# A metaformer layer on one core: what stands at the ends of its stages is placed anew

## Chip, core and metric

One NeuronCore of a Trainium2 chip runs the whole program in one launch. The metric is the device time in microseconds. Engines: PE (TensorE, matrix products), DVE (VectorE), ACT (ScalarE), POOL (GpSimd), and SP (SyncE), which here only issues DMAs. The on-chip memories are SBUF (128 partitions) and PSUM (eight banks of 512 floats a partition, called `bank[0]` to `bank[7]` here).

## What is computed

The input is two images of 512 channels and 64 x 64 places, that is 2 x 4096 tokens. In short:

```
x = x + mamba(norm_channels(x))        # in_proj 512 -> 2048, 4-tap causal convolution, silu,
                                       # x_proj -> (dt, B, C), delta = softplus(dt @ dt_w + dt_b)
                                       # h = exp(delta*A)*h + (delta*u)*B ; y = sum_n(h*C) + u*D
                                       # out = (y * silu(z)) @ out_proj       (16 states, 1024 channels)
t = tokens(x)
t = t + moe(layernorm(t))              # 8 experts, top 2; each expert keeps its best
                                       # int(1.2 * 8192 / 8) = 1228 tokens; 512 -> 2048 gelu -> 512
```

All of it is float32. The experts' products are made of two rounded parts of each operand (`hi` and `lo`), three matrix products for one.

## The kernel before

Four stages, each ended by a barrier of all engines (`barrier`): A, projection and convolution; B, the scan; C, the routing; D, the experts. Each engine has its own instruction order, written out by hand; engines meet at semaphores (`wait_ge`), and a waiting instruction holds up all that stands behind it on its engine. No planner moves anything.

**Stage B** goes over 16 time steps `q` of 256 tokens, two images `b`, and 8 units `c` of 128 channels, each unit in two halves `h` of 8 states. For a unit POOL makes `du = delta * u` (`input_u`), DVE moves it to PSUM (`move_du`), multiplies it by B (`inputs`) and runs the recurrence (`scan`) on decays that ACT makes as eight exponentials a half (`decays`). POOL multiplies the states by C (`times_c`), PE sums over states (`sums`), ACT copies (`copy_yT`), PE turns back (`turn_back`), and DVE gates (`gate`). The output projection, token normalisation, transposes and router logits of a group (`q`, `b`) are done during later groups.

`delta` is a softplus, computed for a whole group in two halves `i` of four units: PE multiplies (`dt_product`), ACT makes relu, abs, the exponential and a line (`relu_abs`, `exp_line`), then ACT and POOL take turns: ACT makes three quadratics in the one buffer `sp_q` (`square`), POOL multiplies each onto `sp_l` and adds the relu at the end (`log_step`, five steps; lines 578, 585, 590). In the loop this is spread over the previous group; for the first group it stands ahead of everything, half 0, then half 1, then `input_u(0,0,0)` (lines 649 to 652).

SP loads at the start of B, in this order: `out_w` (2 MB), the dt weights, `A_log`, `D_skip`, gate weights, dt of both images, then B and C of image 0 as 12 broadcast loads in turn (line 431), then u and z of unit 0 and so on (line 439). One semaphore counts all seven weight loads; ACT, PE and DVE wait for it.

At the end of B, PE does `turn_back` of the last unit, transposes and logits of the last group of image 0, then the last `out_product`, 128 tokens at a time in the single bank `misc_ps`, with ACT's `copy_x1` between; statistics, normalisation, transposes and logits of image 1 follow.

**Stage C** on DVE: a softmax, then the rank of each expert (lines 1542 to 1545: seven shifts, three small operations each), then 15 rounds of a search for each expert's threshold (from line 1562): candidates, comparison (1567), counting reduction (1569), the sum over partitions on PE (line 1210), condition, gain, product with `bits`, new threshold, and last the shift of `bits` (1583). Meanwhile ACT rounds the first expert's weights (`round_w`) and POOL subtracts, chunk by chunk as soon as each is rounded (lines 677 to 683, eight operations of 128x2048).

## Time and profile before

| | |
|---|---|
| Median of 3 runs | 6914.42 us (6912.19 to 6920.11) |
| Profiled execution | 6913.23 us |
| its span | 6911.5 us |
| Busy in the span | PE 5140.1, DVE 5023.2, ACT 3634.7, POOL 3594.1 us |
| Chain that ended last | PE 28%, issue 19%, DVE 18%, POOL 17% |
| Granted clock of TensorE, mean | 0.847 of full speed |

Busy time is summed over the whole span, over four stages with different limits, so no engine stands out. The chain follows the last instruction back to what released it, step by step.

### The profile page before, as it was taken

The numbers are of one execution on the slowest core, as the hardware profiler recorded it, in microseconds if no ns is written. First come the engines' busy times: TensorE is split into PE (matmuls) and PEld (weight loads), VectorE is DVE, ScalarE is ACT, GpSimd is POOL, SyncE is SP. The second block draws the span as 40 slices with busy tenths as digits, with TensorE's granted clock in tenths as the row PEclk, the third lists the DMA queues.
The fourth block names the chain that finished last, engine by engine and source line by source line (L and its number), as shares of the span: only waits on it lengthen the run. The fifth ranks groups of instructions, "written<-read, shape, count | busy, mean of one in ns | idle before, by whom it ended". The sixth has DMA issues, their size and how long they took to land.

```text
span 6911.5 us, 81954 instructions
## 1 busy us (share of the span) xinstructions
PE 5140.1 (74%) x27178; PEld 4223.1 (61%) x27178; DVE 5023.2 (73%) x4107; ACT 3634.7 (53%) x7638; POOL 3594.1 (52%) x1671
## 2 busy tenths in 40 slices
PE   6999974666666656576656566665189999999999
PEld 5666653455545554555445445554078898889888
DVE  5666648999999999999999999997843223322332
ACT  3333336767676767777777777773013333333332
POOL 1111117888888888888888888885201111111111
PEclk9999986777787778777877777777599999999999
DMA  2222232222222222222222222221102112211220
GB/s 88 94 93 87 93 111 51 67 68 67 69 69 68 70 63 71 63 73 64 73 64 70 60 75 63 75 63 43 43 19 70 46 48 75 73 45 48 75 70 7
DMA packets 385307, 454.72 MB, mean 66 GB/s; under 512 B 30387, under 2 KB 312115, under 8 KB 384530
## 3 DMA queue, kind: packets, MB, share of 16 engines
q1 hardware_dynamic: 364946, 414.84, 21.0%
q0 software_dynamic: 20096, 36.68, 2.8%
q8 instruction: 126, 2.06, 0.1%
q14 instruction: 139, 1.14, 0.1%
HBM read 332.12 MB, written 122.88 MB: 66 GB/s over the span
## 4 chain that ended last, share of the span: by engine, by line
PE 28%; issue 19%; DVE 18%; POOL 17%; DMA 1%; POOLq 0%; DVEq 0%; SPq 0%; ACT 0%; ACTq 0%
POOL buffer L570 9%; DVE banks L1421 8%; DVE buffer L1432 6%; PE banks L1276 4%; PE banks L1258 4%; PE banks L1277 4%; PE banks L1278 4%; PE banks L1260 4%; PE banks L1259 4%; POOL buffer L585 3%; POOL buffer L562 2%; DMA buffer<-z_d 1%; POOL buffer L578 1%; POOL buffer L590 1%; POOL buffer L623 1%
## 5 line engine op out<-in xcount | busy, mean ns | idle before, releaser
L570 POOL TENSOR_TENSOR buffer<-buffer 128x2048 f32<-128x2048 f32 x512 | 2135.8, 4173 | 427.3 <-ACT buffer L858 407.5
L1432 DVE TENSOR_TENSOR_SCAN buffer<-buffer,banks 128x2056 f32<-128x2056 f32 x512 | 2268.6, 4431 | 30.1 <-DVE banks L1421 6.2
L866 ACT ACTIVATE buffer<-buffer 128x256 f32<-128x256 f32 x4096 | 1685.2, 495 | 3.2 <-issue 2.6
L1103 PE MATMUL banks<-buffer 128*128 128x128 f32 x8192 | 1372.6, 340 | 101.6 <-POOL buffer L570 101.0
L1103 PEld LDWEIGHTS banks<-buffer 128*128 128x128 f32 x8192 | 1296.4, 182 | 176.4 <-POOL buffer L570 121.0
L1421 DVE TENSOR_TENSOR banks<-banks,buffer 128x2048 f32<-128x2048 f32 x512 | 1174.8, 2295 | 0.3 <-issue 0.2
L1115 PE MATMUL banks<-buffer 128*128 128x128 f32 x512 | 161.3, 414 | 1196.3 <-DVE buffer L1443 1191.8
L715 POOL DMA_INDIRECT out_dram<-buffer x80 | 130.4, 1630 | 1584.0 <-DVE buffer L1737 1213.1
L980 ACT ACTIVATE buffer<-banks,buffer 128x256 f32<-128x256 f32 (+1 forms) x640 | 296.2, 465 | 1198.5 <-PE banks L1260 1198.4
L1115 PEld LDWEIGHTS banks<-buffer 128*128 128x128 f32 x512 | 69.0, 189 | 1314.2 <-DVE buffer L1443 1250.8
L1258 PE MATMUL banks<-buffer 128*128 128x256 f32 (+1 forms) x2560 | 713.9, 279 | 3.9 <-issue 2.4
L1260 PE MATMUL banks<-buffer 128*128 128x256 f32 (+1 forms) x2560 | 713.3, 279 | 0.0
L1259 PE MATMUL banks<-buffer 128*128 128x256 f32 (+1 forms) x2560 | 712.6, 278 | 0.0
L1713 DVE TENSOR_TENSOR buffer<-buffer 128x512 fp32r<-128x512 f32 (+1 forms) x320 | 215.2, 673 | 654.9 <-ACT buffer L984 654.9
L1276 PE MATMUL banks<-buffer 128*128 128x512 f32 (+1 forms) x1280 | 508.4, 397 | 0.0
L1278 PE MATMUL banks<-buffer 128*128 128x512 f32 (+1 forms) x1280 | 505.1, 395 | 0.0
L1277 PE MATMUL banks<-buffer 128*128 128x512 f32 (+1 forms) x1280 | 505.0, 395 | 0.0
L1733 DVE TENSOR_TENSOR buffer<-banks,buffer 128x512 f32<-128x512 f32 x80 | 55.2, 690 | 610.9 <-PE banks L1278 610.9
L1258 PEld LDWEIGHTS banks<-buffer 128*128 128x128 f32 x2560 | 483.7, 189 | 6.5 <-issue 2.6
L1259 PEld LDWEIGHTS banks<-buffer 128*128 128x128 f32 x2560 | 483.7, 189 | 1.7
L1260 PEld LDWEIGHTS banks<-buffer 128*128 128x128 f32 x2560 | 484.4, 189 | 0.0
L531 POOL TENSOR_TENSOR buffer<-buffer 128x1024 f32<-128x1024 f32 x32 | 76.9, 2402 | 767.3 <-PE banks L1037 329.4
(199 smaller groups left out, 9123.5 us busy)
## 6 DMA issues: line engine op xcount, KB each, us to landing
buffer<-xdbl_d SPq DMA_DIRECT2D x256, 384.0 KB, 7.0
buffer<-in_w SPq DMA_DIRECT2D x64, 1024.0 KB, 7.6
z_d<-buffer SPq DMA_DIRECT2D x32, 1024.0 KB, 6.2
u_d<-buffer SPq DMA_DIRECT2D x32, 1024.0 KB, 6.0
buffer<-xdbl_d SPq DMA_DIRECT2D x128, 256.0 KB, 4.6
buffer<-u_d SPq DMA_DIRECT2D x256, 128.0 KB, 2.1
buffer<-z_d SPq DMA_DIRECT2D x256, 128.0 KB, 2.1
buffer<-in_x SPq DMA_DIRECT2D x32, 512.0 KB, 4.6
```

The source lines that it names most:

```text
L570: pool.tensor_tensor(hv, hv, Crep[b][:, h * HN:(h + 1) * HN, :], ALU.mult)\
L866: ins = act.activation(seg(dA[h])[:, n, 1:SEG], delta[b][:, c, :], ACT.Exp, scale=A_neg[:, c * NS + h * HN + n:c * NS + h * HN + n + 1])
L980: act.activation(h_lo[:, h, 0:n], up_ps[h % 3][:, 0:n], ACT.Gelu, bias=b1_s[:, h:h + 1]).then_inc(sem("D_gelu"), 1)
L1103: ins = pe.matmul(yT_ps[:, a * P:(a + 1) * P], seg(hb[(2 * c + h) % 4])[:, k, 1 + a * P:1 + (a + 1) * P], ident, start=False, stop=(h == 1 ...
L1258: pe.matmul(o, hi, x_hi_r[xb][:, kk, 0:n], start=(kk == 0), stop=False)
L1259: pe.matmul(o, hi, x_lo_r[xb][:, kk, 0:n], start=False, stop=False)
L1260: ins = pe.matmul(o, lo, x_hi_r[xb][:, kk, 0:n], start=False, stop=(kk == KD - 1))
L1276: pe.matmul(ps, hi, w2_hi_r[:, h, :], start=(h == 0), stop=False)
L1277: pe.matmul(ps, hi, w2_lo_r[:, h, :], start=False, stop=False)
L1278: ins = pe.matmul(ps, lo, w2_hi_r[:, h, :], start=False, stop=(h == HM - 1))
L1421: dve.tensor_tensor(dbu[:, :, 1:SEG], du_ps.rearrange("p (o t) -> p o t", o=1).broadcast_to([P, HN, TC]), Brep[b][:, h * HN:(h + 1) * HN, ...
L1432: dve.tensor_tensor_scan(hb[(2 * c + h) % 4], dA[h], banks[:, 0:HN * SEG], 0.0, ALU.mult, ALU.add)\
```

## The change

- SP's loads at the start of B: dt weights and dt of image 0 first, then B of image 0, the small weights, C, and `out_w` last, just ahead of u and z. B and C have semaphores of their own, and so have the dt weights, `A_log` and `out_w`; each engine waits for what it uses.
- First group: POOL makes `du` of unit 0 between the halves of the softplus; ACT makes the decays of unit 0 (both halves) behind squares 0 and 1 of half 1, in place of their turn in the loop.
- End of B: the last projection goes to `bank[0]` and `bank[1]`; six of its eight products for 128 tokens come before, and for the next 128 right after, the last `turn_back`; transposes and logits of image 0 come behind the projection, on ACT and DVE too.
- C: POOL's subtractions are cut to 16 of 128x1024. Each waits also for the comparison of a routing round, the first for round 1, and so on, the last two both for round 15. In a round DVE copies `bits[:, 0:NE]` to `gain_bits` and shifts `bits` behind the reduction, before it waits for PE's sum; the shift at the end of the round goes.

```
@@ -405,31 +406,28 @@
             barrier(sp)
 
 
-            s_w = sem("B_weights_loaded")
-            sp.dma_start(out_w, out_wT.rearrange("(c p) m -> p c m", p=P)).then_inc(s_w, 16)
+            s_w = sem("B_dt_weights_loaded")
             sp.dma_start(dt_w[0:R, :], dt_wT).then_inc(s_w, 16)
             sp.dma_start(dt_w[R:R + 1, :], dt_b).then_inc(s_w, 16)
-            sp.dma_start(A_neg, A_log).then_inc(s_w, 16)
-            sp.dma_start(dsk, D_skip).then_inc(s_w, 16)
-            sp.dma_start(gate_w, gate_wT.rearrange("(k p) e -> p k e", p=P)).then_inc(s_w, 16)
-            sp.dma_start(gate_bb, gate_b.broadcast_to([P, NE])).then_inc(s_w, 16)
+            sp.dma_start(A_neg, A_log).then_inc(sem("B_A_loaded"), 16)
 
             def load_dt(q, b):
 
                 at_least(sp, sem("B_dt_multiplied"), 4 * (2 * q + b - 1))
                 sp.dma_start(dtT[b][0:R, :], xdbl_d[0:R, tok(q, b)]).then_inc(sem(f"B_dt_loaded{b}"), 16)
 
-            def load_bc(q, b, piece):
+            def load_bc(q, b, piece, which="bc"):
 
                 n = NB * CI * q + CI * b
                 if piece == 0:
                     at_least(sp, sem("B_scanned"), 2 * (n - CI))
                     at_least(sp, sem("B_c_multiplied"), 2 * (n - CI))
                 n0, n1 = BC_EDGES[piece:piece + 2]
-                for rep, r0 in ((Brep, R), (Crep, R + NS)):
+                for name in which:
+                    rep, r0 = {"b": (Brep, R), "c": (Crep, R + NS)}[name]
                     src = xdbl_d[r0 + n0:r0 + n1, tok(q, b)].rearrange("(a n) t -> a n t", a=1)
                     sp.dma_start(rep[b][:, n0:n1, :], src.broadcast_to([P, n1 - n0, TC]))\
-                        .then_inc(sem(f"B_bc_loaded{b}"), 16)
+                        .then_inc(sem(f"B_{name}_loaded{b}"), 16)
 
             def load_unit(q, b, c):
@@ -467,10 +465,17 @@
                     if c >= BC_FIRST and not last:
                         load_bc(*after(q, b), c - BC_FIRST)
 
-            for b in range(NB):
-                load_dt(0, b)
-            for piece in range(BC_PIECES):
-                load_bc(0, 0, piece)
+            load_dt(0, 0)
+            for which in ("b", "c"):
+                for piece in range(BC_PIECES):
+                    load_bc(0, 0, piece, which)
+                if which == "b":
+                    load_dt(0, 1)
+                    s_w = sem("B_weights_loaded")
+                    sp.dma_start(dsk, D_skip).then_inc(s_w, 16)
+                    sp.dma_start(gate_w, gate_wT.rearrange("(k p) e -> p k e", p=P)).then_inc(s_w, 16)
+                    sp.dma_start(gate_bb, gate_b.broadcast_to([P, NE])).then_inc(s_w, 16)
+            sp.dma_start(out_w, out_wT.rearrange("(c p) m -> p c m", p=P)).then_inc(sem("B_out_w_loaded"), 16)
             for b in range(NB):
                 group_b(0, b, b == 0, False)
@@ -646,10 +651,11 @@
                             if s in POOL_NORM:
                                 normalise(*before(q, b), POOL_NORM.index(s))
 
-            for i in range(2):
-                for k in range(LOG_STEPS):
-                    log_step(0, 0, i, k)
+            for k in range(LOG_STEPS):
+                log_step(0, 0, 0, k)
             input_u(0, 0, 0)
+            for k in range(LOG_STEPS):
+                log_step(0, 0, 1, k)
             for b in range(NB):
                 group_b(0, b, b == 0, False)
@@ -674,13 +680,16 @@
             pool.wait_ge(sem("C_seg"), 1)
             pool.memset(seg0[:, :, 0], 0.0).then_inc(sem("C_tables"), 1)
 
-            for which in (1, 2):
-                for ch in range(CH):
-                    pool.wait_ge(sem(f"D_w{which}_rounded"), ch + 1)
-                    lo = w_chunk(which, w_lo[which], ch)
-                    pool.tensor_tensor(w_chunk(which, w_lo_r[which], ch), lo,
-                                       w_chunk(which, w_hi_r[which], ch).bitcast(F32), ALU.subtract)\
-                        .then_inc(sem(f"D_w{which}_split"), 1)
+            ROUNDS = 15
+            for piece in range(4 * CH):
+                which, ch, half = 1 + piece // (2 * CH), piece // 2 % CH, piece % 2
+                pool.wait_ge(sem("C_hit"), min(piece + 1, ROUNDS))
+                pool.wait_ge(sem(f"D_w{which}_rounded"), ch + 1)
+                rows = slice(2 * half, 2 * half + 2)
+                ins = pool.tensor_tensor(w_chunk(which, w_lo_r[which], ch)[:, rows, :], w_chunk(which, w_lo[which], ch)[:, rows, :],
+                                         w_chunk(which, w_hi_r[which], ch)[:, rows, :].bitcast(F32), ALU.subtract)
+                if half == 1:
+                    ins.then_inc(sem(f"D_w{which}_split"), 1)
             last_token = pool.alloc_register("last_token")
             pool.reg_mov(last_token, T - 1)
@@ -906,7 +915,8 @@
                             keep_state(q, b, c - 1, h)
                         elif not first:
                             keep_state(*before(q, b), CI - 1, h)
-                        decays(q, b, c, h)
+                        if not first or c > 0:
+                            decays(q, b, c, h)
                         if h == 0:
                             if c >= 2:
@@ -930,12 +940,16 @@
                         if not first_pair(q) and s in ACT_TNT:
                             copy_tnT(q - 1, b, ACT_TNT.index(s))
 
+            squares = len(LOG_SQUARES)
             for i in range(2):
                 for a in range(2):
                     relu_abs(0, 0, 2 * i + a)
                 exp_line(0, 0, i)
-                for k in range(len(LOG_SQUARES)):
+                for k in range(squares):
                     square(0, 0, i, k)
+                    if i == 1 and k < squares - 1:
+                        decays(0, 0, 0, k)
+            act.wait_ge(sem("B_weights_loaded"), 48)
             for b in range(NB):
                 group_b(0, b, b == 0, False)
@@ -948,10 +962,10 @@
             for c in (CI - 2, CI - 1):
                 copy_yT(STEPS - 1, 1, c)
             for a in range(TT):
-                copy_tnT(STEPS - 1, 0, a)
-            for a in range(TT):
-                copy_x1(STEPS - 1, 1, a)
+                copy_x1(STEPS - 1, 1, a, bank[a])
+            copy_tnT(STEPS - 1, 0, 0)
             token_rstd(STEPS - 1, 1)
+            copy_tnT(STEPS - 1, 0, 1)
             for a in range(TT):
                 copy_tnT(STEPS - 1, 1, a)
@@ -1182,6 +1196,8 @@
 
             for r in range(4):
                 dt_product(0, 0, r)
+            pe.wait_ge(sem("B_weights_loaded"), 48)
+            pe.wait_ge(sem("B_out_w_loaded"), 16)
             for b in range(NB):
                 group_b(0, b, b == 0, False)
@@ -1189,19 +1205,26 @@
                     group_b(q, b, False, False)
             for b in range(NB):
                 group_b(STEPS - 1, b, False, b == 1)
+            def last_out(a, c0, c1):
+
+                for c in range(c0, c1):
+                    pe.matmul(bank[a], yg[1][c][:, a * P:(a + 1) * P], out_w[:, c, :], start=(c == 0), stop=False)
+
+            pe.wait_ge(sem("B_scanned"), 2 * CI * NB * STEPS)
+            pe.wait_ge(sem("B_gated"), CI * NB * STEPS - 2)
+            last_out(0, 0, CI - 2)
             turn_back(STEPS - 1, 1, CI - 1)
+            last_out(1, 0, CI - 2)
             pe.wait_ge(sem("B_gated"), CI * NB * STEPS)
+            pe.wait_ge(sem("B_xt_loaded"), 16 * NB * STEPS)
             for a in range(TT):
-                transpose_tn(STEPS - 1, 0, a)
-                pe.wait_ge(sem("B_logits_kept"), TT * (2 * STEPS - 2) + a)
-                logit(STEPS - 1, 0, a)
-            for a in range(TT):
-                for part in range(OUT_PARTS):
-                    out_product(STEPS - 1, 1, a, part)
-            for a in range(TT):
-                transpose_tn(STEPS - 1, 1, a)
-                pe.wait_ge(sem("B_logits_kept"), TT * (2 * STEPS - 1) + a)
-                logit(STEPS - 1, 1, a)
+                last_out(a, CI - 2, CI)
+                pe.matmul(bank[a], ident, x1[:, a, :], start=False, stop=True).then_inc(sem("B_out_done"), 1)
+            for b in range(NB):
+                for a in range(TT):
+                    transpose_tn(STEPS - 1, b, a)
+                    pe.wait_ge(sem("B_logits_kept"), TT * (2 * STEPS - 2 + b) + a)
+                    logit(STEPS - 1, b, a)
             barrier(pe)
 
@@ -1501,10 +1524,10 @@
             for c in (CI - 2, CI - 1):
                 gate(STEPS - 1, 1, c)
             for a in range(TT):
-                keep_logits(STEPS - 1, 0, a)
-            for a in range(TT):
                 statistics(STEPS - 1, 1, a)
             aggregate(STEPS - 1, 1)
+            for a in range(TT):
+                keep_logits(STEPS - 1, 0, a)
             for a in range(TT):
                 keep_logits(STEPS - 1, 1, a)
@@ -1568,6 +1591,9 @@
                 dve.wait_ge(sem("C_hit"), i + 1)
                 dve.tensor_reduce(cnt.rearrange("p (t e) -> p t e", e=NE), hits_v, AX_X, ALU.add)\
                     .then_inc(sem("C_counted"), 1)
+                dve.tensor_copy(gain_bits, bits[:, 0:NE]).then_inc(sem("C_bits_kept"), 1)
+                dve.wait_ge(sem("C_bits_kept"), i + 1)
+                dve.tensor_scalar(bits, bits, 2, None, ALU.logical_shift_right).then_inc(sem("C_bits_done"), 1)
                 dve.wait_ge(sem("C_total"), i + 1)
                 dve.tensor_scalar(cond, bank[0][:, 0:TRY * NE], float(CAP), None, ALU.is_ge).then_inc(sem("C_cond"), 1)
                 dve.wait_ge(sem("C_cond"), i + 1)
@@ -1576,11 +1602,10 @@
                     .then_inc(sem("C_gain"), 1)
                 dve.wait_ge(sem("C_gain"), i + 1)
 
-                dve.tensor_tensor(gain_i, gain, bits[:, 0:NE], ALU.mult).then_inc(sem("C_gain_bits"), 1)
+                dve.tensor_tensor(gain_i, gain, gain_bits, ALU.mult).then_inc(sem("C_gain_bits"), 1)
                 dve.wait_ge(sem("C_gain_bits"), i + 1)
                 dve.tensor_tensor(thr, thr, gain_i, ALU.bitwise_or).then_inc(sem("C_thr"), 1)
                 dve.wait_ge(sem("C_thr"), i + 1)
-                dve.tensor_scalar(bits, bits, 2, None, ALU.logical_shift_right).then_inc(sem("C_bits_done"), 1)
                 dve.wait_ge(sem("C_bits_done"), i + 1)
 
             link(dve.tensor_tensor(gtm, wm, over_j(thr.bitcast(F32)), ALU.is_gt))
```

Of the cuts: `times_c` and `inputs` wait for the C and B semaphores (16 x 6 a group); `copy_x1` takes the bank as an argument; ACT and PE wait at the start for `A_log` and for the dt weights alone.

## Rows read from the trace of the kernel before

**Rows 1.** Busy time by stretch: us, engines (instructions), PEclk, DMA share, GB/s

```profile
1000.00:1056.00 56.00, 8.26 (x16) 4.65 (x16) 0.92 (x16) 29.46 (x41) 23.88 (x11) 0.52 0.67 165
...
1056.00:4787.00 3731.00, 2330.97 (x11510) 1888.47 (x11510) 3670.93 (x2228) 2642.50 (x6032) 3179.37 (x1387) 0.76 0.25 66
...
5068.00:6911.00 1843.00, 1823.99 (x11840) 1630.84 (x11840) 547.43 (x939) 591.23 (x1017) 218.84 (x160) 1.00 0.20 54
```

**Rows 2.** Timeline of SP's queue, 1005 to 1033: start, us, line, operation

```profile
1005.77 23.06 SPq L431 DMA_DIRECT2D buffer<-xdbl_d  x12
...
1030.79 2.42 SPq L439 DMA_DIRECT2D buffer<-z_d  x1
```

**Rows 3.** DMA of line 439 at 1030.8 (z of unit 0), issue to landing

```profile
DMA to landing us min/median/max: 7.5/7.5/7.5
```

**Rows 4.** Timeline of ACT, first seam, with idle time before and its releaser

```profile
1010.97 1.28 ACT L816 ACT_TABLE_LOAD   x1 [13.92 <-DMA buffer<-in_gate_b]
...
1048.30 1.15 ACT L850 ACTIVATE buffer<-buffer 128x1024 f32<-128x1024 f32 x1 [2.52 <-POOL buffer L585]
...
1050.54 6.47 ACT L866 ACTIVATE buffer<-buffer 128x256 f32<-128x256 f32 x16
```

**Rows 5.** Timeline of POOL, first seam

```profile
1038.66 2.35 POOL L578 TENSOR_TENSOR buffer<-buffer 128x1024 f32<-128x1024 f32 x1 [1.66 <-ACT buffer L842]
...
1053.19 2.35 POOL L590 TENSOR_TENSOR buffer<-buffer 128x1024 f32<-128x1024 f32 x1
```

**Rows 6.** Timeline of DVE, first seam

```profile
1056.36 0.43 DVE L1406 TENSOR_TENSOR banks<-banks,buffer 128x256 f32<-128x256 f32 x1 [55.31 <-POOL buffer L562]
...
1059.21 4.43 DVE L1432 TENSOR_TENSOR_SCAN buffer<-buffer,banks 128x2056 f32<-128x2056 f32 x1
...
1073.33 4.43 DVE L1432 TENSOR_TENSOR_SCAN buffer<-buffer,banks 128x2056 f32<-128x2056 f32 x1
```

**Rows 7.** Timeline of PE, second seam

```profile
4791.73 1.97 PE L1103 MATMUL banks<-buffer 128*128 128x128 f32 x16 [0.16 <-POOL buffer L570]
...
4801.14 8.66 PE L1131 MATMUL banks<-buffer 128*128 128x512 f32 x16
...
4811.35 7.13 PE L1131 MATMUL banks<-buffer 128*128 128x512 f32 x16 [0.69 <-ACT buffer L887]
...
4825.39 1.11 PE L1145 MATMUL banks<-buffer 128*128 128x128 f32 x4 [6.05 <-POOL buffer L625]
```

**Rows 8.** Timeline of DVE, second seam, last instruction

```profile
4832.74 0.17 DVE L1464 TENSOR_TENSOR buffer<-banks,buffer 128x8 f32<-128x8 f32 x1 [3.41 <-PE banks L1152]
```

**Rows 9.** Timeline of DVE, ranking in the routing stage

```profile
4840.54 0.56 DVE L1544 TENSOR_TENSOR buffer<-buffer 128x384 f32<-128x384 f32 x1
...
4841.13 4.75 DVE L1545 TENSOR_TENSOR buffer<-buffer 128x384 f32<-128x384 f32 x1
...
4873.99 4.53 DVE L1543 TENSOR_TENSOR buffer<-buffer 128x192 f32<-128x192 f32 x1
```

**Rows 10.** Timeline of POOL, routing stage

```profile
4840.57 37.74 POOL L681 TENSOR_TENSOR buffer<-buffer 128x2048 fp32r<-128x2048 f32 x8 [5.40 <-ACT buffer L962]
```

**Rows 11.** Timeline of DVE, first routing round

```profile
4885.73 1.75 DVE L1569 TENSOR_REDUCE buffer<-buffer 128x24 f32<-128x1536 f32 x1
...
4888.19 0.18 DVE L1572 TENSOR_SCALAR buffer<-banks 128x24 f32<-128x24 f32 x1 [0.71 <-PE banks L1210]
...
4889.61 0.18 DVE L1563 TENSOR_TENSOR buffer<-buffer 128x24 int32<-128x24 int32 x1 [0.41 <-DVE buffer L1583]
```

**Rows 12.** Lines 1451 and 1346, each by itself: duration ns min/median/max

```profile
L1451 DVE BATCH_NORM_STATS2 buffer<-buffer x64: 680/682/694, 1231.2 to 4820.0; 128x6 f32<-128x512 f32 x64
...
L1346 DVE TENSOR_SCALAR buffer<-buffer x96: 539/542/2624, 209.1 to 882.1; 128x512 f32<-128x512 f32 x96
```

**Rows 13.** DVE groups between 1060 and 4787: busy us, mean ns, idle before

```profile
L1432 DVE TENSOR_TENSOR_SCAN buffer<-buffer,banks 128x2056 f32<-128x2056 f32 x512 | 2268.6, 4431 | 30.1 <-DVE banks L1421 6.2 <-PE banks L1103 0.4
```

More of the change, by code:

```diff
@@ L288, in metaformer_layer @@
         gain_i = arena.take(NE).bitcast(I32)
+        gain_bits = arena.take(NE).bitcast(I32)
         need = arena.take(NE)
@@ L566, in times_c @@
                 if c == 0 and h == 0:
-                    pool.wait_ge(sem(f"B_bc_loaded{b}"), 32 * BC_PIECES * (q + 1))
+                    pool.wait_ge(sem(f"B_c_loaded{b}"), 16 * BC_PIECES * (q + 1))
                 pool.wait_ge(sem("B_state_kept"), m + 1)
@@ L812, in _ @@
             barrier(act)
-            act.wait_ge(sem("B_weights_loaded"), 112)
+            act.wait_ge(sem("B_A_loaded"), 16)
             nc.scalar.preload_act_table_set("natural_log_exp_and_others")
@@ L882, in copy_yT, with copy_x1 @@
                 act.activation(yT, yT_ps[:, 0:TT * P], ACT.Copy).then_inc(sem("B_yT_copied"), 1)
-            def copy_x1(q, b, a):
+            def copy_x1(q, b, a, out_ps=misc_ps):
                 act.wait_ge(sem("B_out_done"), TT * (2 * q + b) + a + 1)
-                act.activation(x1[:, a, :], misc_ps, ACT.Copy).then_inc(sem("B_x1_copied"), 1)
+                act.activation(x1[:, a, :], out_ps, ACT.Copy).then_inc(sem("B_x1_copied"), 1)
             def token_rstd(q, b):
@@ L1070, in _ @@
             barrier(pe)
-            pe.wait_ge(sem("B_weights_loaded"), 112)
+            pe.wait_ge(sem("B_dt_weights_loaded"), 32)
             pe.wait_ge(sem("B_set_up"), B_CONSTANTS)
@@ L1397, in _ @@
                 dve.memset(seg(t)[:, :, 0], 0.0).then_inc(sem("B_set_up"), 1)
-            dve.wait_ge(sem("B_weights_loaded"), 112)
+            dve.wait_ge(sem("B_weights_loaded"), 48)
             dve.wait_ge(sem("B_set_up"), B_CONSTANTS)
@@ L1413, in inputs @@
                 if c == 0 and h == 0:
-                    dve.wait_ge(sem(f"B_bc_loaded{b}"), 32 * BC_PIECES * (q + 1))
+                    dve.wait_ge(sem(f"B_b_loaded{b}"), 16 * BC_PIECES * (q + 1))
                 at_least(dve, sem("B_scanned"), m)
```

## The prediction

> **What bounds the kernel now.** I read the table of stretches first [rows 1]. It gives projection and convolution (0 to 1000 us), scan (1056 to 4787), routing (4833 to 5068) and experts (5068 to 6911), with seams between the first three. In the scan VectorE (DVE) is busy 3670.9 of 3731 us, in the experts TensorE (PE) 1824.0 of 1843 us at a granted clock of 1.00, that is 2.4 GHz. The change touches neither loop. In the first seam DVE is busy 0.92 of 56 us. So I went on to the timelines of the seams and of the routing, and read in each which wait ends last.
>
> The sum is made against the profiled execution: 6913.23 us around a span of 6911.5, 1.2 below the median of 6914.42.
>
> **1. Load order and first softplus.** The first VectorE work of the scan needs `du` of unit 0, which GpSimd (POOL) makes only after both halves of the first softplus. The first step of half 1 starts at 1038.66, its last addition runs 1053.19 to 1055.54 [rows 5]. DVE's move of `du` follows at 1056.36, the first scan at 1059.21, the third (first of unit 1) at 1073.33 [rows 6].
>
> After the change POOL makes `du` of unit 0 between the halves. Scans one and two need that, B, and the decays that ACT now makes among its squares. Scan three needs `du` of unit 1, which still stands behind half 1 in POOL's order. So what counts is when half 1 ends. Two things move it:
> - POOL's instruction for `du` waits for u and z of unit 0, and all of half 1 is queued behind it. These two loads stand behind everything else: the twelve B and C loads take SP 23.06 us, z is issued at 1030.79 [rows 2] and lands 7.5 us later [rows 3], at 1038.3. The new order puts `out_w` (2 MB) between C and u, but the bytes ahead of u and z are the same, so I keep 1038.3. PE and ACT no longer wait for `out_w`: ACT sat 13.92 us until 1010.97 for the last of the weights [rows 4] and should start 4 to 7 us sooner, but this hides behind z. `du` takes 0.7, to 1039.1: half 1 starts 0.4 later than before.
> - ACT's decays. Sixteen take 6.47 us [rows 4], eight 3.25. The first eight follow square 0, early enough. Square 1 ended 2.52 before 1048.30 [rows 4], now at 1046.2; the second eight last from there to 1049.5, while POOL's multiplication ends at 1048.7. That is when square 2 would have started: 0.8 on the path.
>
> Half 1 then ends at 1055.5 + 0.4 + 0.8 = 1056.7, `du` of unit 1 at 1057.4. From there to the scan it takes 0.1 and, from DVE's move on, 1059.21 - 1056.36 = 2.85 us: scan three starts at 1060.35 instead of 1073.33, **13.0 us** gained. (Scan one, at 1042, and two, at 1049.6, fit ahead of it.) POOL's products by C start only at 1057.4, two at once, 8.3 us; `du` of unit 2 is ready at 1066.5 and DVE asks for it at 1071.7. Bounds: without the wait for z the limit is ACT, some 7 us sooner, and the gain is 20; with z 5 us later (two thirds more than its 7.5) it is 8.
>
> **2. Last output projection.** PE's last sums end at 4793.7; then come transposes and logits of the other image, and only at 4801.14 the projection: 8.66 us for the first 128 tokens and, after ACT has emptied the one bank, 7.13 from 4811.35 for the second, eight products each [rows 7]. With the closing product it ends at 4819.34, where PE sits idle for 6.05 us until the first normalised tile [rows 7]; DVE's last logits end at 4832.91 [rows 8]. After the change there are two banks, and six of eight products of each half don't wait for the last gates. 18 products at 7.13 / 8 = 0.89 are 16.0, the turning back 0.4, and of the 1.5 that the first half pays for a lower clock I take 0.6: from 4793.7 this ends at 4810.7, 8.6 earlier. The displaced transposes and logits, at most the 7.4 us between sums and projection, fall into the 6.05 us of idle time. The closing ones find a busier PE than before, so perhaps a higher clock. I take **9.0 us**; bounds 7 (the displaced ones stick out) and 10.
>
> **3. Ranks without the weight split.** Seven loops of three small two-input operations rank the experts. One with 384 columns takes 0.56 us; the next of the same shape takes 4.75, and so on through eight of them to one of 192 columns with 4.53 [rows 9]. They stand exactly while POOL does its eight subtractions of 128x2048, 37.74 us in one piece [rows 10]: each DVE operation waits for one of POOL's. The eight sum to 37.15 us; free they take 0.56 (384 columns), 3 x 0.49 (320), 3 x 0.43 (256) and 0.36 (192), on the line through the free ones: 3.67. With POOL held back until the first round, **33.5 us** go. Nobody in this stage waits for the split, only the barrier behind it. I see no bound much lower, except that the wait moves to part 4.
>
> The Trainium skill, page "SBUF — State Buffer", section "SBUF: two separate sides", says that VectorE and GpSimd share one port pair, and that the loser blocks for the winner's whole instruction where VectorE has two SBUF inputs or a two-port mode. The trace agrees, with 4.6 against 0.43 us. By that rule the pieces placed in the rounds are not free either: see next.
>
> **4. The rounds.** The comparison of the first round ends 0.03 before the reduction behind it, at 4885.70 [rows 11]. The piece of split (128x1024) starts 0.08 after that end and lasts 2.35, as POOL's other operations of that size [rows 5], to 4888.13. The reduction (4885.73 to 4887.48) reads one input; the nearest operation beside a busy POOL is the scan's BATCH_NORM_STATS2, never above 0.694 us [rows 12], so I leave it free. Then come the new copy and the moved shift. Alone they fit into the 0.71 us that DVE waits for PE's sum [rows 11]. But the first stage's TENSOR_SCALAR, also with one SBUF input, takes 0.542 at the median and up to 2.624 [rows 12]: that kind does wait for POOL. Copy and shift, 0.18 each and 0.04 between, then end at 4888.55, and the next step starts at 4888.59 instead of 4888.19: +0.40. The shift gone from the tail gives back 0.20. Net +0.20 in each of 15 rounds: **+3.0**. In the last round two pieces stand together, and the second blocks shift or gain: **+2.4**. Bounds: neither blocked, -3.0 and 0; every operation beside a piece blocked, +29.
>
> Sum: -13.0 - 9.0 - 33.5 + 5.4 = -50.1, so 6913.2 - 50.1 = **6863 us**.
>
> **Rivals.**
> - A, copy and shift are not held by POOL. For it: they are tiny, and PE's sum covers them. Against: TENSOR_SCALAR's row. The rounds cost 6.0 less: 6857.
> - B, the reduction shares the port too. It starts 0.05 ahead of POOL's piece, which then runs 4887.5 to 4889.85; copy and shift end at 4890.3, 1.7 more per round, 26 in all: 6889. Against it: BATCH_NORM_STATS2.
> - C, the ranks are slow for a reason other than POOL. The free one of the same shape speaks against it: 6896.
> - D, slower than before: POOL enters the scan two products late and never gets back. It is busy 3179 of 3731 us [rows 1]. If in each of the 32 groups DVE waited once for a 2.35 us step of the logarithm queued ahead of a `du`, that is 75 us: 6938. It decides above 50.1 / 32 = 1.6 us a group. Against it: POOL has 552 us of idle time to recover 8.3 in, and DVE's idle time before all the scans is only 30.1 us [rows 13].
>
> **How the numbers follow.** Forecast 0.62, with its own range 6857 to 6870; A 0.17; B 0.07; C 0.03; D 0.03; the rest, 0.08, for parts 1 and 2 giving little (z late, projection at the low clock), 6872 to 6882. The range 6852 to 6879 leaves out B, C, D and some of the rest, under 2 in 10. A difference of 0.2%, 14 us, is about what can be told from no change. Faster 0.95, same 0.02, slower 0.03 (D).
>
> **What would show it.** Right: scan three 13 us nearer to the end of the first stage, with POOL's first `du` 38 us after the seam's first load; the projection over 17 us after the last sums; no ranking operation above 0.7 us; rounds of 6.1 us, copy and shift together over 0.8. Wrong: rounds of 5.7 (A) or 7.8 (B), ranks still at 4.6 (C), DVE idle ahead of the scans far over 30 us (D), POOL's first `du` 5 us sooner or later.

## The result and the profile after

The changed kernel takes 6875.86 us (median of 4 runs, 6873.73 to 6887.89), the kernel before 6917.26 on the same chip (4 runs, 6912.19 to 6923.59): a ratio of 0.9943, 95% interval 0.9926 to 0.9961. The forecast was 6863, with a range of 6852 to 6879. The profiled execution took 6877.6 us around a span of 6875.8, 35.7 less than the span before. (The medians are 41.4 apart: the profiled execution before was 4 us faster than the median of these four, the one after 1.7 slower.) This is where the 35.7 us came from, in small differences that sum to 35.8 after rounding:

```
                                            forecast   measured
projection and convolution (no edit there)      0        +1.6
1 start of the scan stage                     -13.0      +7.3
2 last output projection                       -9.0     -10.0
3 ranks                                       -33.5     -33.5
4 rounds (14 periods, then the last one)       +5.4      -0.1
everything behind the rounds                    0        -1.1
sum                                           -50.1     -35.8
```

Parts 2 to 4 together gave 6.5 us more than forecast. Part 1 lost 7.3 us where 13 were to be gained, a miss of 20 us that the other parts in part made good: the median is 13 above the forecast. The miss in part 1 is what the experiments are about.

The two stretches on both sides of the seam, as in [rows 1] (us, then busy time and instructions of PE, PEld, DVE, ACT and POOL, the granted clock, the DMA share, GB/s):

```profile
1001.00:1061.00 60.00, 8.26 (x16) 4.66 (x16) 1.06 (x16) 22.69 (x31) 12.32 (x6) 0.50 0.69 131
1061.00:4796.00 3735.00, 2326.66 (x11510) 1884.72 (x11510) 3671.24 (x2228) 2649.14 (x6041) 3191.03 (x1392) 0.76 0.27 66
```

The seam is 60 us long instead of 56, and the DMA queues move 131 GB/s in it instead of 165. Behind it the scan is what it was. VectorE's idle time ahead of its scans, 30.1 us in [rows 13], is now (group of the scan instruction, the last figures being the idle time and what ended it):

```profile
L1455 DVE TENSOR_TENSOR_SCAN buffer<-buffer,banks 128x2056 f32<-128x2056 f32 x512 | 2269.0, 4432 | 30.6 <-DVE banks L1444 6.4 <-ACT buffer L875 0.6 <-PE banks L1117 0.2
```

So rival D, a GpSimd that never catches up, did not come.

**Part 1.** SP's queue in the seam, start and duration in us, to be held against [rows 2]:

```profile
1003.13 9.84 SPq L429 DMA_DIRECT2D buffer<-xdbl_d  x6
1013.01 2.52 SPq L417 DMA_DIRECT2D buffer<-xdbl_d  x1
1015.57 2.60 SPq L475 DMA_DIRECT2D buffer<-in_D_skip  x1
...
1023.61 12.35 SPq L429 DMA_DIRECT2D buffer<-xdbl_d  x6
1036.00 2.93 SPq L478 DMA_DIRECT2D buffer<-in_out_wT  x1
1038.97 6.74 SPq L437 DMA_DIRECT2D buffer<-u_d  x1
1045.76 2.55 SPq L437 DMA_DIRECT2D buffer<-z_d  x1
```

POOL in the same stretch; in brackets its idle time before the instruction, and what ended it:

```profile
1028.12 2.34 POOL L595 TENSOR_TENSOR buffer<-buffer 128x1024 f32<-128x1024 f32 x1
1060.39 0.72 POOL L567 TENSOR_TENSOR buffer<-buffer 128x256 f32<-128x256 f32 x1 [29.93 <-DMA buffer<-z_d]
1061.07 2.35 POOL L583 TENSOR_TENSOR buffer<-buffer 128x1024 f32<-128x1024 f32 x1
...
1078.49 0.72 POOL L567 TENSOR_TENSOR buffer<-buffer 128x256 f32<-128x256 f32 x1
```

And DVE's first and third scan, as in [rows 6]:

```profile
1064.10 4.44 DVE L1455 TENSOR_TENSOR_SCAN buffer<-buffer,banks 128x2056 f32<-128x2056 f32 x1
...
1082.10 4.44 DVE L1455 TENSOR_TENSOR_SCAN buffer<-buffer,banks 128x2056 f32<-128x2056 f32 x1
```

Half 0 of the softplus was done at 1030.5, and then POOL stood for 29.93 us for z of unit 0. SP issued z at 1045.76 instead of 1030.79, and it took 14.5 us to land instead of 7.5. The remaining chain is what the prediction drew: POOL's `du` at 1060.39, all of half 1 behind it, `du` of unit 1 at 1078.49, the scan 3.6 later. It only starts 22 us later than forecast, 1.6 of which come from the stage before.

From here on the seam is measured from SP's first load in it, because the stage before ends at a different time in each execution, though its code is the same everywhere: that load goes out at 999.84 in the profile of before, at 1001.47 in that of after, and anywhere from 997.9 to 1005.3 in the experiments. On this measure POOL's first `du` starts at 58.9 us, the third scan at 80.6 (before: 73.5), and the last scan of the stage at 3790.2 (before: 3782.9). The 7.1 us lost at the third scan are all still there at the last.

**Part 2.** PE in the second seam, as in [rows 7]:

```profile
4800.68 1.97 PE L1117 MATMUL banks<-buffer 128*128 128x128 f32 x16 [0.18 <-POOL buffer L575]
4802.48 5.32 PE L1211 MATMUL banks<-buffer 128*128 128x512 f32 x12
...
4817.30 1.02 PE L1222 MATMUL banks<-buffer 128*128 128x512 f32 x2
...
4824.36 1.11 PE L1159 MATMUL banks<-buffer 128*128 128x128 f32 x4 [1.45 <-POOL buffer L630]
```

The projection ends 15.7 us after the last sums (forecast: 17), with a granted clock of 1.00 all through it, where the kernel before had 0.82 in the first 9 us of its projection (4801 to 4810). The idle time before the first normalised tile is 1.45 instead of 6.05. From the sums' end to DVE's last logits it was 39.2 us and is 29.2.

**Parts 3 and 4.** DVE in the ranking and the first round, as in [rows 9] and [rows 11]:

```profile
4839.51 0.56 DVE L1567 TENSOR_TENSOR buffer<-buffer 128x384 f32<-128x384 f32 x1
...
4844.44 0.36 DVE L1568 TENSOR_TENSOR buffer<-buffer 128x192 f32<-128x192 f32 x1
...
4849.21 0.18 DVE L1586 TENSOR_TENSOR buffer<-buffer 128x24 int32<-128x24 int32 x1 [0.20 <-DVE buffer L1577]
...
4851.22 1.75 DVE L1592 TENSOR_REDUCE buffer<-buffer 128x24 f32<-128x1536 f32 x1
4852.89 0.76 DVE L1594 COPY buffer<-buffer 128x8 int32<-128x8 int32 x1
4853.69 0.18 DVE L1596 TENSOR_SCALAR buffer<-buffer 128x24 int32<-128x24 int32 x1
4853.77 0.18 DVE L1598 TENSOR_SCALAR buffer<-banks 128x24 f32<-128x24 f32 x1
...
4854.97 0.18 DVE L1586 TENSOR_TENSOR buffer<-buffer 128x24 int32<-128x24 int32 x1 [0.41 <-DVE buffer L1607]
...
4933.90 2.27 DVE L1596 TENSOR_SCALAR buffer<-buffer 128x24 int32<-128x24 int32 x1
```

and POOL's piece of the split in that round:

```profile
4851.27 2.35 POOL L689 TENSOR_TENSOR buffer<-buffer 128x1024 fp32r<-128x1024 f32 x1 [17.13 <-DVE buffer L1590]
```

No ranking operation is above 0.62 us any more, and the time from DVE's first instruction of the routing stage to the first round falls from 50.67 to 17.18 us. The first round takes 5.76 us instead of 5.89, and the mean of the 14 periods between the starts of the 15 rounds is 5.73 instead of 5.88. POOL's piece stands beside the whole reduction and does not lengthen it: 1.75 before, 1.75 after. The 8-column copy behind it takes 0.76 instead of the 0.16 that it takes alone (below), and ends 0.03 after POOL's piece.

### The profile page after: what moved, and what is told of

Its sections match the earlier page's. It is cut to its first block, busy times and chain, and to the rows that moved or that the text cites. A ratio compares the mean times of both kernels' runs of the same rounds, so it can differ in the third digit from the quotient of the medians.

```text
span 6875.8 us, 82011 instructions
## 1 busy us (share of the span) xinstructions
PE 5135.9 (75%) x27178; PEld 4219.9 (61%) x27178; DVE 5001.3 (73%) x4122; ACT 3635.0 (53%) x7638; POOL 3593.2 (52%) x1679
## 4 chain that ended last, share of the span: by engine, by line
PE 28%; issue 19%; DVE 18%; POOL 17%; DMA 1%; POOLq 0%; DVEq 0%; SPq 0%; ACT 0%; ACTq 0%
POOL buffer L575 9%; DVE banks L1444 8%; DVE buffer L1455 7%; PE banks L1283 4%; PE banks L1299 4%; PE banks L1281 4%; PE banks L1301 4%; PE banks L1300 4%; PE banks L1282 4%; POOL buffer L590 3%; POOL buffer L567 2%; DMA buffer<-z_d 1%; POOL buffer L583 1%; POOL buffer L595 1%; POOL buffer L628 1%
```

## The experiments

Two theories for the late u and z (the expectation for x1 counts the second as two, 2 and 3). By the first, the order of the sources costs it: the new order reads six times from the 16 rows of B and then six times from the 16 rows of C, the old one in turn, and loads that read the same rows get in each other's way. By the second, the small loads between B and C and the 2 MB of `out_w` ahead of u and z cost it: SP sits 2.5 to 2.9 us in each. For the first speaks the rate while B alone is loaded, 87 GB/s between 1010 and 1020 us, where the kernel before has 155 with B and C in turn. (Between 1000 and 1010 it is 79 against 261, but there the kernel before also moves the 2 MB of `out_w`.)

**x1, B and C in turn.** All else as in the changed kernel.

```diff
-            for which in ("b", "c"):
-                for piece in range(BC_PIECES):
-                    load_bc(0, 0, piece, which)
-                if which == "b":
+            for piece in range(BC_PIECES):
+                load_bc(0, 0, piece)
+                if piece == BC_PIECES // 2 - 1:
                     load_dt(0, 1)
```

> The changed kernel with the B and C loads of the first group issued in turn again (B, C, B, C), the small loads in the middle and out_w behind all. Theory 1 (six loads of B in a row, then six of C, move at about 80 GB/s where loads in turn moved at about 155): z of unit 0 lands near 39 us after the seam's first issue instead of 59, POOL's first du starts about 20 us sooner, the third scan about 20 us sooner, and the kernel takes about 6856 us. Theory 2 (the four small loads stand in a full queue at 2.6 us each) and theory 3 (out_w right in front of u): nothing of that changes, du within 3 us of the changed kernel's, about 6875 us.

It took 6866.28 us (6860.75 to 6867.96), a ratio to before of 0.9927 (0.9910 to 0.9943). `du` starts at 42.4 and the third scan at 64.1, 16.5 us sooner than in the changed kernel, with the same bytes and the small loads and `out_w` still in front of u and z. Part 1 is then worth 9.4 us instead of costing 7.1. Of the 20 us expected, 16.5 came, and the median is 9.6 below that of the changed kernel: in the profiled execution of x1 the seam's first load goes out 3.9 us later, and the way from the last scan to the end is 2.8 longer.

**x2, the small loads ahead of B.** B and C one after the other as in the changed kernel.

```diff
+            load_dt(0, 1)
+            ... (D_skip, gate_w, gate_b)
             for which in ("b", "c"):
                 for piece in range(BC_PIECES):
                     load_bc(0, 0, piece, which)
-                if which == "b":
-                    load_dt(0, 1)
-                    ... (D_skip, gate_w, gate_b)
```

> The changed kernel with dt of image 1, D_skip and the gate weights issued ahead of B instead of between B and C; B still in one row, C in another, out_w last. Theory 2 (small loads in a full queue): du of unit 0 about 8 to 10 us sooner, about 6866 us. Theory 1 (B in a row, C in a row are slow): within 3 us of the changed kernel, about 6875 us, with the DMAs still at about 80 GB/s from 4 to 50 us into the seam.

6882.15 us (6873.72 to 6886.68), ratio 0.9949 (0.9932 to 0.9965). `du` at 60.4, third scan at 82.2: nothing gained. SP now passes the small loads in 0.4 to 0.5 us each, and sits instead 27.41 us in the twelve loads (9.84 + 12.35 in the changed kernel) and 13.10 in u of unit 0 (6.74). Its 10 us in the small loads were time in which its queue was full anyway. With x1, which gains although `out_w` still stands right ahead of u, the second theory falls.

**x7 and x8, what it is about the source.** x1 changes what is read in turn and what is written in turn. x7 keeps x1's order and destinations, but the C loads of the first group read B's rows, so that the true C of that group is left out. x8 reads B and then C, but far pieces of each follow one another.

```diff
-                    rep, r0 = {"b": (Brep, R), "c": (Crep, R + NS)}[name]
+                    rep, r0 = {"b": (Brep, R), "c": (Crep, c_row)}[name]
...
+                load_bc(0, 0, piece, c_row=R)
```

> As the run with B and C in turn, but the six C loads of the first group read B's rows (this leaves the true C of that group out), so the destinations alternate and the sources do not. Theory 1a (the rate hangs on the source: many readers on the same few rows in HBM): 80 GB/s or less in the first 20 us of these loads, du of unit 0 at 59 us or later. Theory 1b (it hangs on the destination, one buffer in SBUF against two): about 150 GB/s and du at 42 us as with true sources.

```diff
-                for piece in range(BC_PIECES):
+                for piece in (0, 3, 1, 4, 2, 5):
                     load_bc(0, 0, piece, which)
```

> The changed kernel, all B before all C, but the six pieces of each in the order 0, 3, 1, 4, 2, 5, so that neighbours in the queue read rows 9 apart instead of 3. Theory 1a in the form that near rows collide: a higher rate than 80 GB/s, du of unit 0 clearly before 59 us. Theory 1b, or a collision of all 16 rows of B alike: 80 GB/s and du at 59 us.

The rates in three of the 10 us windows, first of the changed kernel:

```profile
1010.00:1020.00 10.00, 2.10 (x5) 1.16 (x4) 0.00 (x0) 7.05 (x8) 4.69 (x2) 0.50 0.63 87
...
1030.00:1040.00 10.00, 0.00 (x0) 0.00 (x0) 0.00 (x0) 7.39 (x12) 0.46 (x1) 0.50 0.60 74
```

of x1:

```profile
1010.00:1020.00 10.00, 4.70 (x10) 2.32 (x8) 0.00 (x0) 6.70 (x9) 2.46 (x2) 0.50 0.69 166
1020.00:1030.00 10.00, 0.00 (x0) 0.00 (x0) 0.00 (x0) 5.17 (x6) 4.99 (x3) 0.50 0.69 148
```

and of x7:

```profile
1010.00:1020.00 10.00, 3.31 (x7) 1.59 (x6) 0.00 (x0) 5.87 (x7) 4.69 (x2) 0.50 1.02 85
1020.00:1030.00 10.00, 2.07 (x4) 1.16 (x4) 0.00 (x0) 5.26 (x7) 5.35 (x3) 0.50 0.89 86
1030.00:1040.00 10.00, 0.00 (x0) 0.00 (x0) 0.00 (x0) 8.57 (x14) 1.67 (x1) 0.50 0.73 77
```

x7 took 6885.43 us (one run), `du` starting at 63.7: though its destinations alternate as in x1, it moves data as slowly as the changed kernel. So alternating the destination is not enough, and it is the second source that makes x1 fast; whether two sources would do with a single destination was not tried. x8 took 6873.75 us (one run) at 85 and 86 GB/s in its first two windows, `du` at 57.6, third scan at 79.3: inside B's 16 rows it does not matter which pieces are neighbours. The last figure in each row, in GB/s, is the finding. Its neighbour misleads: the DMA share is 0.63 at 87 GB/s and 0.69 at 166, and even 1.02 at 85, so the busy share does not tell how much is moved.

**x3 and x5, another order.** x3 puts u and z of unit 0 ahead of B and leaves the rest. x5 does that, issues all small loads next, then B and C in turn, then `out_w`.

```diff
+            load_unit(0, 0, 0)
             for which in ("b", "c"):
```

The same two loads are skipped at their old place in the loop, in x5 too.

> The changed kernel with u and z of unit 0 issued right behind dt of image 0, ahead of B. All theories that put the loss on the late z: du of unit 0 starts when half 0 of the softplus ends, 29 us after the seam's first issue instead of 59, the third scan 29 us sooner, about 6847 us. If B in a row is slow, B may land later than that du, and the first scan waits for B, but it has until about 48 us. Rival (z is not what half 1 waits for, but the weights or ACT): little changes.

x3: 6862.39 us (6856.48 to 6867.32), ratio 0.9924 (0.9907 to 0.9940), where 6847 was expected. The first `du` starts at 29.0, 29.9 us sooner than in the changed kernel, as expected, but the third scan only 17.7 sooner, at 62.9. POOL in x3 shows why:

```profile
1029.84 0.72 POOL L569 TENSOR_TENSOR buffer<-buffer 128x256 f32<-128x256 f32 x1
...
1046.95 2.35 POOL L597 TENSOR_TENSOR buffer<-buffer 128x1024 f32<-128x1024 f32 x1
1060.09 0.73 POOL L569 TENSOR_TENSOR buffer<-buffer 128x256 f32<-128x256 f32 x1 [10.79 <-DMA buffer<-z_d]
```

Half 1 ends at 1049.3, and then POOL waits 10.79 us for z of unit 1, which still stands behind B, C and `out_w`. The wait had moved to the next unit.

```diff
+            load_unit(0, 0, 0)
+            load_dt(0, 1)
+            ... (D_skip, gate_w, gate_b)
+            for piece in range(BC_PIECES):
+                load_bc(0, 0, piece)
             sp.dma_start(out_w, ...)
```

> The changed kernel with both repairs: u and z of unit 0 behind dt of image 0, then dt of image 1 and the small weights, then B and C in turn, then out_w. If the two separate runs add as their timelines say, du of unit 0 starts 29 us after the seam's first issue, z of unit 1 lands near 42 us, before half 1 of the softplus ends at 48.5, and the third scan starts at 52 to 53 us instead of 80.6 (changed), 64.1 (in turn) and 62.9 (unit first): about 6848 us. Rival (another transfer, C or out_w for PE, now ends last): third scan at 60 or later, over 6855.

x5: 6857.63 us (6854.46 to 6862.59), ratio 0.9920 (0.9904 to 0.9937). SP and DVE in x5:

```profile
1002.76 0.37 SPq L410 DMA_DIRECT2D buffer<-in_dt_wT  x1
...
1006.78 0.51 SPq L475 DMA_DIRECT2D buffer<-in_gate_b  x1
1007.32 23.28 SPq L429 DMA_DIRECT2D buffer<-xdbl_d  x12
```

```profile
1039.39 0.17 DVE L1440 TENSOR_TENSOR banks<-banks,buffer 128x8 f32<-128x8 f32 x1 [6.21 <-DMA buffer<-xdbl_d]
...
1041.85 4.44 DVE L1455 TENSOR_TENSOR_SCAN buffer<-buffer,banks 128x2056 f32<-128x2056 f32 x1
...
1055.97 4.44 DVE L1455 TENSOR_TENSOR_SCAN buffer<-buffer,banks 128x2056 f32<-128x2056 f32 x1
```

The small loads now cost SP 0.4 to 0.5 us each, being issued while the queue is empty. The third scan starts at 53.2 and the last at 3763.1, 27 us sooner than in the changed kernel. Now B is what DVE waits for, 6.21 us, and then works through its first three scans without a gap; POOL's `du` of units 0 and 1 no longer wait for z. The timeline came as expected; the median is 18.2 us lower than that of the changed kernel, less than the timeline shows, and about 10 above what I had expected. The profiled execution is 23.1 lower (span 6852.7): of the 27.1 us gained at the last scan, 1.3 are lost ahead of the seam's first load and 2.7 behind the last scan. This is the fastest kernel of the study, some 58 us below the kernel before.

**x4 and x9, the start taken apart.** x4 has the old start (loads and softplus) with the other three parts. x9 has the old order of the loads, but the new order of the softplus and its own semaphores for each load.

```diff
-            load_dt(0, 0)
-            for which in ("b", "c"): ... (B, then C, small loads between, out_w last)
+            for b in range(NB):
+                load_dt(0, b)
+            for piece in range(BC_PIECES):
+                load_bc(0, 0, piece)
```

with `out_w` and the small loads ahead of these in both; x4 also takes back `half 0, du, half 1` in POOL and the split decays in ACT.

> The changed kernel with the start of the scan as before (load order, one semaphore, both softplus halves ahead of du, decays in the loop); the last projection, the ranks and the rounds as changed. If the start costs 7.1 us, as the two traces say: third scan at the time of before, counted from the seam, and about 6869 us, that is 45 below the kernel before. If the change of the start gains as forecast: about 6889.

> The changed kernel with the loads of the scan's start issued in the order of before (out_w, small weights, dt of both images, B and C in turn, u and z), but with the new semaphores, du between the softplus halves and the decays among the squares. This is the sum of the prediction with its assumption made true: z of unit 0 lands 38.5 us after the seam's first issue, du starts there, and the third scan starts at 60.5 us instead of 73.5 (before) and 80.6 (changed), so the kernel is 20 us below the changed one and 7 below the one with the old start, about 6856 to 6863. Rival (reordering the softplus gives nothing even with z in time, since something else holds half 1): third scan at 68 or later.

x4: 6870.26 us (6867.79 to 6880.39), ratio 0.9938 (0.9922 to 0.9955); third scan at 73.3, last at 3782.7, both as before to within 0.25 us. x9: 6861.39 us (6859.58 to 6861.77), ratio 0.9919 (0.9903 to 0.9936). DVE in x9:

```profile
1046.63 4.43 DVE L1453 TENSOR_TENSOR_SCAN buffer<-buffer,banks 128x2056 f32<-128x2056 f32 x1
...
1064.64 4.43 DVE L1453 TENSOR_TENSOR_SCAN buffer<-buffer,banks 128x2056 f32<-128x2056 f32 x1
```

Counted from the first load at 1002.36, `du` starts at 40.6, the third scan at 62.3 and the last at 3771.7. The rearranged softplus alone, with the loads left as they were, gains 11.2 us, of the 13.0 forecast; the 1.8 are z, which comes 2.1 later after the first load than before. The new order of the loads costs 80.6 - 62.3 = 18.3 us, of which x1 got back 16.5 by the order of B and C alone.

The parts can be checked against each other. From the start of the last scan to the end of the span it is 2128.8 us in the kernel before, 2084.1 in the changed one, and 2084.8 to 2086.9 in x1 to x5, x7, x8 and x9. So everything that differs among those lies before the last scan, and parts 2 to 4 are worth 42 to 45 us in each.

**x6, the old body of a round.** The copy goes, the shift returns to the end of the round; the pieces of the split stay in the rounds.

```diff
-                dve.tensor_copy(gain_bits, bits[:, 0:NE]) ...
-                dve.tensor_scalar(bits, bits, 2, None, ALU.logical_shift_right) ...
...
+                dve.tensor_scalar(bits, bits, 2, None, ALU.logical_shift_right) ...   # last in the round
```

> The changed kernel with the body of a routing round as before: no copy to gain_bits, the shift of bits at the end of the round; the pieces of the split stay one to a round. The piece ends before PE's sum is used, so no operation should wait for it: rounds of 5.89 us as before the change, against 5.74 of the changed kernel. The last round costs 0.18 to 2.4 more, as the second piece there meets the product with bits. If instead the pieces themselves cost something in each round, over 5.89.

6879.23 us (one run). DVE in two rounds of x6:

```profile
4855.89 1.75 DVE L1592 TENSOR_REDUCE buffer<-buffer 128x24 f32<-128x1536 f32 x1
4858.36 0.18 DVE L1595 TENSOR_SCALAR buffer<-banks 128x24 f32<-128x24 f32 x1 [0.72 <-PE banks L1233]
...
4859.77 0.18 DVE L1586 TENSOR_TENSOR buffer<-buffer 128x24 int32<-128x24 int32 x1 [0.40 <-DVE buffer L1606]
...
4865.65 0.18 DVE L1586 TENSOR_TENSOR buffer<-buffer 128x24 int32<-128x24 int32 x1 [0.39 <-DVE buffer L1606]
```

The period is 5.88 us, as before the change, with POOL's piece beside the reduction and nothing held: the piece alone costs a round of the old body nothing. Only in the last round, where two pieces stand together, the second holds an operation: the 8-column product of the gain with `bits` (line 1602) takes 1.81 us instead of 0.17. What the copy and the moved shift give is 0.15 us a round (5.88 against the mean of 5.73).

**x10, the split early again, in 16 halves.** The pieces no longer wait for a round, so they run during the ranking.

```diff
-                pool.wait_ge(sem("C_hit"), min(piece + 1, ROUNDS))
```

> The changed kernel without the wait for the rounds: POOL does its 16 half pieces of the weight split as soon as ACT has rounded them, that is during the ranking. Theory (each two-input operation of DVE waits for one whole instruction of POOL, however long): 16 operations stretched by about 2.3 us each, some 35 us more before the first round, as much as with eight pieces of 4.2 before the change; rounds of 5.7 us, copy 0.18. Rival (what costs is the number of pieces that meet an operation, eight or so): half of that, about 18 us.

6905.46 us (one run), 29.6 more than the changed kernel. DVE in x10:

```profile
4837.55 0.56 DVE L1566 TENSOR_TENSOR buffer<-buffer 128x384 f32<-128x384 f32 x1
4838.15 2.59 DVE L1567 TENSOR_TENSOR buffer<-buffer 128x384 f32<-128x384 f32 x1
...
4872.46 2.26 DVE L1566 TENSOR_TENSOR buffer<-buffer 128x64 f32<-128x64 f32 x1
4874.76 2.26 DVE L1567 TENSOR_TENSOR buffer<-buffer 128x64 f32<-128x64 f32 x1
...
4883.35 0.16 DVE L1593 COPY buffer<-buffer 128x8 int32<-128x8 int32 x1
4883.55 0.18 DVE L1595 TENSOR_SCALAR buffer<-buffer 128x24 int32<-128x24 int32 x1
4884.14 0.18 DVE L1597 TENSOR_SCALAR buffer<-banks 128x24 f32<-128x24 f32 x1 [0.42 <-PE banks L1232]
```

Sixteen ranking operations are stretched by 2.03 us each, 32.5 in all, and the time to the first round is 49.74 us instead of 17.18, 32.6 more. The number of stretched operations follows the number of POOL's, and each is longer by a fixed amount whatever its own size (0.23 to 0.56 us when free), 2.03 us beside a POOL operation of 128x1024 and 4.2 beside one of 128x2048. So DVE's operation waits for a whole one of POOL's; a shared rate would stretch the long ones more. The rounds, now free of POOL, take 5.67 us, 0.06 less than with a piece in them.

The Trainium skill says, on the page "SBUF — State Buffer", section "SBUF: two separate sides", that of a VectorE instruction with two SBUF inputs and a GpSimd instruction that reads SBUF, whichever starts first has the port pair that they share for its whole length, and the other blocks fully. The trace agrees: 2.59 us against 0.56 for the same shape.

## Why the prediction was right and wrong

**Part 1, wrong, and the step is one sentence: "the bytes ahead of u and z are the same, so I keep 1038.3".** The bytes are the same, the time is not. I took SP's 23.06 us for twelve loads [rows 2] and the landing of z behind them as the price of twelve loads in any order, when it was the price of B and C in turn. In B-only and C-only order the same bytes move at 74 to 87 GB/s; in turn, the 10 us windows between 1010 and 1030 show 144 to 172 (before, x1, x5, x9). The twelve loads themselves hold SP no longer than before (9.84 + 12.35 us): the lost time stands in what comes behind them in the full queue, 10.43 us in dt and the small loads, 2.93 in `out_w`, 6.74 in u, and z takes 14.5 us to land instead of 7.5. It landed at 58.8 us after the first load, not at 38.5. This was not in any row of before, since in that kernel no two neighbours read the same rows; but the change swaps the order of the very loads whose landing I put on the path, and I gave that order no bound of its own. "With z 5 us later" was the worst that I allowed; it came 20 later. Everything else in part 1 held: `du` between the halves, half 1 behind z, scan three as the one that counts. x9, which has the load order that the sum had assumed, gains 11.2 us there and takes 6861.39 in all, against the 6863 forecast.

That PE's and ACT's earlier start "hides behind z" held: ACT starts 8.2 us sooner after the seam's first load, where 4 to 7 were forecast, and in the changed kernel nothing of that is seen behind the late z. It becomes worth something when u and z go first (x3, x5). The bound "without the wait for z ... the gain is 20" is met by x5, whose third scan is 20.3 us sooner than that of the kernel before.

**Part 2, right.** 10.0 against 9.0, at the upper bound of 7 to 10. The projection was 1.3 us shorter than worked out; 0.6 of that had been kept for a low clock, which did not come (1.00 all through). The hope that the closing transposes and logits find a higher clock failed: it is 0.50 in both kernels (4825 to 4833 before, 4824 to 4832 after), and they take as long as before (1.11 and 1.85 us).

**Part 3, right.** 33.49 against 33.5. The durations along the line through the free operations (0.49, 0.43, 0.36) are the measured ones. x10 shows the cause, as the slow operations come back when POOL's pieces do, and rival C falls.

**Part 4, right in what is held, wrong in when it ends.** Copy and shift together do take over 0.8 us (0.98 from the copy's start to the shift's end), and the reduction is free, so rival B falls and rival A's premise with it. But I let the copy start only after POOL's piece and then run 0.18, and the shift after it, for a next step 0.40 late. In the trace the copy ends 0.03 after the piece, and the next step starts 0.08 after the shift's start, without waiting for its end. So it is 0.07 to 0.09 late, the tail gives back 0.2, and a round is 0.15 shorter on the mean instead of 0.20 longer: -2.1 over 14 periods instead of +2.8. A period of 5.7 was the sign that I had given to rival A; it came although the copy is held. The last round, with two pieces, is 1.96 us longer (7.65 against 5.69), where 0.2 + 2.4 was forecast: its shift takes 2.27 us, held by the second piece.

**The range.** That it held the time is luck: the errors had opposite signs, 20 us too optimistic in part 1, 6.5 too pessimistic in parts 2 to 4. The forecast's own range, 6857 to 6870, did not hold it. The result lies in the 6872 to 6882 that I had left, with a chance of 0.08, to "z late, projection at the low clock"; z was late, and far beyond the 5 us that I had allowed it.

What stays open is why loads from the same 16 rows slow each other. The runs show that alternating the destination alone does not help (x7), and neither does another order inside B's 16 rows (x8). Whether what counts is that the rows are others, or how far apart they lie (16 rows between B and C, 9 between x8's first two pieces), no run tells apart, nor which piece of the memory or of the DMA engines is at its limit. x7 and x8 are single executions, but their `du` starts 15 us or more later than in x1, counted from the seam's first load. Nor do I know why the medians of x1 and x5 are closer to the changed kernel's than their timelines: the scatter of the stage before, 7.5 us between executions of one code, would be enough, but only the profiled execution of each kernel shows it.

## What to carry to other kernels

Moving a load can cost more than its bytes: look at what its neighbours in the queue read, and where all partitions read the same few rows, try loads from other rows between them (16.5 us here). When the first consumer waits for the last load of a queue, issue that load first, and then look at the next unit's, which is late next. And count a seam from an event of its own, not from the start of the kernel, so that the scatter of what lies ahead does not hide 10 us in it.

## What the runs showed of the hardware

- Loads of rows to all 128 partitions run at 74 to 87 GB/s where all in flight read the same 16 rows (changed kernel, x2, x7, x8), and at 144 to 172 where two such sets are read in turn (before, x1, x5, x9). The busy share of the DMA engines does not tell the two apart (0.63 and 1.02 in the first case, 0.69 in the second).
- SP needs 0.4 to 0.5 us to issue a small load with an empty queue (x5) and 2.5 to 2.7 with a full one (changed kernel). Moving the small loads does not save that time: SP then spends it in other loads (x2).
- A DVE copy of 8 columns is held by a running POOL operation (0.76 us against 0.16), a TENSOR_REDUCE of 1536 columns beside the same operation is not (1.75 both ways). The two-input operations of the ranking are each longer by 2.03 us beside POOL operations of 128x1024 (x10), and by 4.2 beside those of 128x2048 (before).
